# A decoder layer on one core: the first guess of each inverse root as a power on GpSimd

**Profile.** One profiled execution on the slowest core, in us unless ns is written; L12 is line 12 of the kernel. 1 busy time (PEld: TensorE's weight loads), 2 busy tenths in 40 slices (PEclk: granted clock), 3 DMA queues, 4 the chain that ended last, 5 costly groups with the idle time before them and its releaser, 6 DMA issues.

```text
span 197.7 us, 4294 instructions
## 1 busy us (share of the span) xinstructions
PE 185.3 (94%) x1292; PEld 141.2 (71%) x1292; DVE 154.0 (78%) x360; ACT 107.9 (55%) x439; POOL 123.6 (63%) x181
## 2 busy tenths in 40 slices
PE   7999999999999999899799999899999999999960
PEld 7758676667777777566455566466999998989950
DVE  0347556678888888997996999999799984997874
ACT  3056998999999988861024000044344872645530
POOL 2023246548585859696759999998455467747540
PEclk9999999999999999999999999999999999999997
DMA  4699800040000002401112323320000000101011
GB/s 129 181 321 381 324 2 27 12 128 2 3 0 5 0 0 51 167 27 56 53 57 76 100 91 89 96 80 27 0 3 0 0 5 2 55 0 38 18 53 53
DMA packets 10804, 13.40 MB, mean 68 GB/s; under 512 B 1536, under 2 KB 9856, under 8 KB 10400
## 3 DMA queue, kind: packets, MB, share of 16 engines
q1 hardware_dynamic: 10176, 12.96, 20.5%
q10 hardware_dynamic: 608, 0.20, 0.4%
HBM read 12.10 MB, written 1.05 MB: 67 GB/s over the span
## 4 chain that ended last, share of the span: by engine, by line
PE 32%; DVE 8%; issue 4%; POOL 4%; DVEq 2%; ACT 1%; POOLq 0%; ACTq 0%
PE bank L1116 9%; PE bank L1240 5%; PE bank L1117 5%; PE bank L1242 5%; PE bank L1241 5%; POOL hT_lo L581 2%; DVE z L753 2%; DVE x_sb L938 1%; POOL x2T_lo L574 1%; DVE stats L635 1%; DVEq L633 1%; PE bank L1214 1%; PE bank L1218 1%; DVE x_sb L858 1%; DVE vT L762 1%
## 5 line engine op out<-in xcount | busy, mean ns | idle before, releaser
L277 ACT ACTIVATE probs<-bank,bound 128x128 f32<-128x128 f32 x128 | 45.6, 381 | 5.8 <-DVE bound L696 5.1
L431 POOL TENSOR_TENSOR kM<-kT,const_sb 128x512 f32<-128x512 f32 x15 | 15.8, 1054 | 29.6 <-ACT kT L269 29.6
L1116 PE MATMUL bank<-kv,toep_sb 128*128 128x512 f32 x64 | 33.1, 598 | 1.0 <-DVE z L753 0.8
L477 POOL TENSOR_TENSOR kv<-vT,ctx_c 128x512 f32<-128x512 f32 (+1 forms) x32 | 33.5, 1072 | 0.1
L581 POOL TENSOR_TENSOR hT_lo<-probs,hT_hi 128x256 fp32r<-128x256 f32 x32 | 24.0, 760 | 14.5 <-PE bank L1242 7.4
L696 DVE TENSOR_REDUCE bound<-bank 128x4 f32<-128x512 f32 x32 | 20.6, 686 | 14.1 <-PE bank L1052 14.1
L938 DVE SCALAR_TENSOR_TENSOR x_sb<-bank,weight,x_sb 128x256 f32<-128x256 f32 x62 | 26.2, 476 | 5.3 <-PE bank L1242 5.3
L277 ACT ACTIVATION_READ_ACCUMULATOR probs<-bank,bound 128x1 f32 x128 | 28.1, 220 | 0.0
L1117 PEld LDWEIGHTS bank<-kv,toep_sb 128*128 128x128 f32 x64 | 12.2, 190 | 15.3 <-issue 15.3
L383 ACT ACTIVATE probs<-bank 128x256 f32<-128x256 f32 x32 | 12.2, 382 | 19.3 <-PE bank L1242 19.2
L753 DVE TENSOR_TENSOR z<-bank,ctx_c 128x512 f32<-128x512 f32 x32 | 21.2, 682 | 1.7 <-PE bank L1117 1.0
(11 more groups left out here) (116 smaller groups left out, 421.8 us busy)
## 6 DMA issues: line engine op xcount, KB each, us to landing
toep_sb<-in_toep SPq DMA_DIRECT2D x32, 128.0 KB, 2.0
ffn_sb<-in_ffnT SPq DMA_DIRECT2D x2, 1024.0 KB, 8.7
xT_sb<-in_xT SPq DMA_DIRECT2D x8, 128.0 KB, 5.1
x_sb<-in_x SPq DMA_DIRECT2D x1, 1024.0 KB, 8.4
ctx_r<-in_ctx_rows SPq DMA_DIRECT2D x1, 1024.0 KB, 10.6
ctx_c<-in_ctx_cols SPq DMA_DIRECT2D x1, 1024.0 KB, 10.8
out<-x SPq DMA_DIRECT2D x7, 128.0 KB, 1.7
w_sb<-in_WT SPq DMA_DIRECT2D x2, 256.0 KB, 3.9
```

The source lines that it names most:

```text
L277: ins = nc.scalar.activation(probs[:, c, t, r * S:(r + 1) * S], ps_heads[c][t][:, r * S:(r + 1) * S], ACT.Exp, bias=bound[:, c, t, r:r + 1 ...
L477: nc.gpsimd.tensor_tensor(kv[:, slot].rearrange("p (m j i) -> p m j i", i=CH, j=CH), at(vT).unsqueeze(2).to_broadcast(shape), at(ctx_c).un ...
L1116: mm(ps_conv[slot][:], near, kv[:, slot], start=True, stop=False)
```

**Old kernel.**

| what | value |
|---|---|
| time, median of 3 (lowest to highest) | 199.74 us (199.65 to 200.05) |
| profiled execution, its time | 199.66 us |
| its span | 197.7 us |
| PE busy | 185.3 us (94%) |
| DVE busy | 154.0 us (78%) |
| POOL busy | 123.6 us (63%) |
| ACT busy | 107.9 us (55%) |

**Reference program.**

```python
def _layernorm(x, axis=-1, eps=1e-05):
    m = jnp.mean(x, axis=axis, keepdims=True)
    v = jnp.var(x, axis=axis, keepdims=True)
    return (x - m) / jnp.sqrt(v + eps)
...
    x = _layernorm(x + _L0_attn_ref(x, L0_attn_Wq, ...), axis=-1)
    x = _layernorm(x + _L0_xattn_ref(x, L0_xattn_k, fside_S2_0, ctx_2048, ctx_2048, 8), axis=-1)
    x = _layernorm(x + _L0_ffn_ref(x, L0_ffn_wg, L0_ffn_w1, L0_ffn_w2), axis=-1)
```

**Modification.** ACT no longer takes logarithm and exponential for the roots. POOL multiplies `nw_h` by -2 into `spread_now` and raises it to the power -0.5 into `rstd`. In the 12 calls with a Newton step on POOL this stands right ahead of that step; for the two others it stands after split 6 of the first pair and after the last split.

```diff
+        spread_now = sb("spread_now", [S, HB])
+        minus_half = sb("minus_half", [S, HB])
...
-            def log_variance(call, n, at=0):
-                act.wait_ge(var_ready, call + 1)
-                nc.scalar.activation(logs[:, at:at + n], nw_h[:, at:at + n], ACT.Ln, scale=-2.0).then_inc(logged, 1)
-            def guess_root(call, n, at=0):
-                act.wait_ge(logged, call + 1)
-                nc.scalar.activation(rstd[:, at:at + n], logs[:, at:at + n], ACT.Exp, scale=-0.5).then_inc(guessed, 1)
...
+            nc.gpsimd.memset(minus_half[:], -0.5).then_inc(cleared, 1)
...
+            def guess_root(call, n, at=0):
+                cols = slice(at, at + n)
+                pool.wait_ge(var_ready, call + 1)
+                nc.gpsimd.tensor_scalar(spread_now[:, cols], nw_h[:, cols], -2.0, None, ALU.mult).then_inc(spread_ready, 1)
+                pool.wait_ge(spread_ready, call + 1)
+                nc.gpsimd.tensor_tensor(rstd[:, cols], spread_now[:, cols], minus_half[:, cols], ALU.pow).then_inc(guessed, 1)
...
             def inverse_root(call):
+                guess_root(call, 1)
                 pool.wait_ge(guessed, call + 1)
...
             def inverse_roots(call, at, n):
+                guess_root(call, n)
                 pool.wait_ge(guessed, call + 1)
...
                 split_hidden(e, e, e < HID_BUFS)
+                if e == 6:
+                    guess_root(B + 1, HB)
...
                     final_offsets(p - 1)
+            guess_root(B + B // 2 + 1, 2, 2)
```

More of the change, by code:

```diff
@@ L48 @@
 LAST_ROOT_AT = 5
-GUESS_AT = 5
 WARM = 6
@@ L114, in program @@
         rstd = sb("rstd", [S, HB])
-        logs = sb("logs", [S, HB])
+        spread_now = sb("spread_now", [S, HB])
+        minus_half = sb("minus_half", [S, HB])
         three_halves = sb("three_halves", [S, HB])
@@ L179, in program @@
         x1_summed, x1_ready = sem("x1_summed"), sem("x1_ready")
-        var_ready, logged, guessed, newton = sem("var_ready"), sem("logged"), sem("guessed"), sem("newton")
+        var_ready, spread_ready, guessed, newton = sem("var_ready"), sem("spread_ready"), sem("guessed"), sem("newton")
         offset_mult, offset_ready, offset_here = sem("offset_mult"), sem("offset_ready"), sem("offset_here")
@@ L326, in _ @@
                         vT_out(b - 3)
-                    log_variance(b - 2, 1)
-                    guess_root(b - 2, 1)
                 if c == 1 and 2 <= b < 2 + W_PARTS // 2:
@@ L332, in _ @@
                     weights_hi(b - 2, 0)
-            log_variance(B - 2, 1)
-            guess_root(B - 2, 1)
             vT_out(B - 3)
             vT_out(B - 2)
-            log_variance(B - 1, 1)
-            guess_root(B - 1, 1)
             vT_out(B - 1)
@@ L344, in _ @@
                 weights_hi(part, 1)
-            log_variance(B, HB)
-            guess_root(B, HB)
             def x2_norm(n):
@@ L391, in _ @@
             relu(E, 0)
-            log_variance(B + 1, HB)
-            guess_root(B + 1, HB)
             relu(E + 1, 1)
@@ L399, in _ @@
             x2T_out(1)
-            log_variance(B + 2, 2)
-            guess_root(B + 2, 2)
             for k in range(E + 5, E * B // 2):
-                if k % E == GUESS_AT and k > E + GUESS_AT:
-                    log_variance(B + 1 + k // E, 2)
-                    guess_root(B + 1 + k // E, 2)
                 relu(k, k % E)
@@ L411, in _ @@
             final_norm(B // 2 - 2)
-            log_variance(B + B // 2 + 1, 2, 2)
-            guess_root(B + B // 2 + 1, 2, 2)
             act.wait_ge(last_ready, 2)
@@ L1304, in _ @@
                        ).then_inc(expert_done, 1)
-CLEARED = 3
+CLEARED = 4
 GATE_SHIFTED = 3
```

**After the run.** Slower: a run takes 2.3% more time than it did.

The changed kernel takes 205.16 us (median of 4, 203.26 to 205.22) where the kernel before takes 199.90 us beside it (199.65 to 201.12). The ratio is 1.0226, with a 95% interval of 1.0167 to 1.0285: slower, by 3.3 to 5.7 us, and whether by more than 2% is open. The forecast of 200.9 us and its range up to 203.3 us are both too low.

What follows compares the result with a forecast made beforehand. TensorE was taken as busy almost throughout the expert stage; -0.4 - 0.5 + 0.6 + 0.3 + 0.6 + 0.15 = +0.75 us, some +1.2 us with a 0.4 us power, gave 200.9 us, range 199.5 to 203.3.

Steps and rivals of the forecast that it cites:

- the pair roots: Expert-stage roots between two splits of the hidden rows: +0.6 us at 187.32, +0.3 us near 179, +0.6 us near 167.
- The price of a power: POOL's power had no row; a two-column product of 0.20 us was its lower bound, 0.4 us used for the forecast.
- a power of a microsecond: Case of a much longer power on POOL: the kernel would take about 203 us.
- The tail: Last root, where POOL's multiplication and power replace 0.47 us of ACT in the chain: +0.15 us.
- Attention: Attention's roots: POOL idles over a microsecond waiting for each guess, so the added work costs nothing there.
- The gain on ACT: Removing ACT's logarithm and exponential gives TensorE back 0.4 us at one place and about 0.5 us at another.
- the pair ahead of the second x2 transposes: ACT's two root instructions at 160.77, ahead of a relu the gate rows wait for behind POOL: 0.4 us back.
- the wait of 2.08 us: ACT stands still for a variance ahead of 175.22, its relu comes late, TensorE loses about 0.5 us: a gain.
- the prediction's +0.75: Sum of the gains on ACT and the costs on POOL, in us, with the power at its lower bound.

Runs made afterwards that it cites:

- the changed kernel again: The changed kernel run once more with no edit; 204.83 us (203.09 to 205.65), ratio 1.0211 to the kernel before.

**Why the prediction was wrong.**

The direction was right, the size was not: the forecast said +1.2 us over 199.74 us, with 203.3 us (+3.6 us) as the end of its range, and the runs show 4.7 us from the first root on (5.3 us between the medians). The main cause of the slowdown is the length of POOL's power. It takes 0.57, 0.71 and 1.04 us for one, two and four columns where a product takes 0.2 us; with a cheap addition in its place, in the same order and with the same hand-overs, the kernel took 163.8 us from the first variance on instead of 167.3 us (162.6 us before the change), which is three quarters of the loss. In what follows a split is POOL's subtraction of a rounded tile of hidden rows that TensorE's next expert matmuls wait for, and the pair roots are the three two-column roots that POOL makes between two splits in the expert stage.

- **The price of a power was the first term that failed.** The prediction took the nearest row, a product of 0.20 us, as a lower bound, and made its forecast with 0.4 us. It was 0.71 us at the pair roots and the last one. At the four exposed places (the three pair roots and the last root) this is some 0.3 us each beyond the forecast, about 1.2 us. This alone would have left the time near 202.5 us (199.74 and 2.75 us), within the range. The forecast did say what a power of a microsecond would give, some 203 us, but gave it too little weight. Its own addition was also off by a little: 0.75 us and three times 0.2 us make 1.35 us, not 1.2. The Trainium skill (GPSIMD Engine Reference, "3.1 Elementwise — side-by-side cycle accounting") puts a GpSimd `tensor_tensor` at about 2.6 cycles an element, the pace at which its one read port takes two inputs. The trace does not agree for a power: it costs about 0.16 us for each further column, where a product of four columns is 0.007 us longer than one of one.
- **Two roots were not priced at all, and they carry the time out of the range.** The prediction put a price on the roots of attention, the pair roots and the last one, and passed over the two four-column roots. The root at the end of the convolution cost 0.8 us: POOL's next product for the convolution came so late that TensorE stood idle for 0.59 us. The root that DVE refines in the first expert pair cost 1.0 us, by a second effect: held up by the power, POOL did three splits without a gap while DVE refined the root, and three small DVE instructions, 0.48, 0.16 and 0.16 us before, took 0.66 us each beside them. With only these two roots back on ACT both steps disappeared (1.8 us by the first expert pair), and 1.3 us of it reached the end, half a microsecond having been lost again over a stretch at half clock.
- **The pair roots were rightly placed and too small.** A step of 0.6 us was forecast behind two of them and 0.3 us behind the other. The splits behind them lie 1.4, 1.1 and 1.1 us further behind. The order was as described: the power stands between two splits, and TensorE waits for the second. With its multiplication and hand-overs it puts 1.10 us between them where the forecast had at least 0.6 us, and at the last pair root TensorE's wait grew from 0.28 to 1.37 us.
- **The tail was forecast at 0.15 us** and measured 0.63 us, again the power.
- **Attention was right.** It was said to cost nothing, since POOL idles there for over a microsecond a root. With the power in attention alone the kernel took 199.76 us at a ratio of 0.9975 (0.9931 to 1.0018), 0.2 us over the kernel before by the profile.
- **The gain on ACT was about right.** It was put at 0.4 us for the pair ahead of the second x2 transposes and 0.5 us for the wait of 2.08 us. The changed kernel catches up 0.31 and 0.81 us at these places. With useless instructions kept on ACT in the old places the wait returned (2.25 us, and some 0.6 us of it reached TensorE), both gains were gone at their places, and the kernel was 1.4 us slower: 0.8 us of this arose at the wait, and the other 0.6 us stood at split 20 already, behind a stretch at half clock that may have part in it.
- **The sum.** With the power at 0.71 us, 0.5 us above the lower bound at four places, the prediction's +0.75 becomes +2.75 us; the two unpriced roots add 0.8 and 1.0 us: 4.5 us, near the 4.7 us measured. That these parts add up so well is partly luck. So corrected, the pair roots add 3.0 us and the gains take off 0.9 us; measured were 3.5 and 1.4 us, and 0.3 us of the gains has no known cause.
- **Open:** why four of the altered kernels had a stretch of some 3 us at half clock (0.50) near 167 us in their profiles, and the kernel before and the changed one had not. TensorE was idle for 0.2 to 0.4 us some 2 us ahead of it, but so it was in the others. It need not be a matter of the kernel: other executions of the kernel before, which have no profile, took some 201.3 instead of 199.7 us at a mean granted clock of 0.986 to 0.988 instead of 0.993 to 0.996, and one such stretch would lower it by 0.009 (an estimate: its shortfall of 1.7 us, out of 197.7 us). No run tried it.

**What to carry to other kernels.**

Before an operation is moved to another engine, price that very operation there, at each of its widths: the row of a neighbour with the same shape is no bound from above, and where none is to be had, the range must hold several times the neighbour. Then go through *every* call and ask what stands behind it on the new engine, with its slack: here eight calls of fourteen were free, and two that nobody had looked at made 1.8 of 4.7 us. An engine that is held up also works off its queue in one piece afterwards, and small instructions of another engine can slow down beside it at just that time, as DVE's did here from 0.16 to 0.66 us.

**What the runs showed of the hardware.**

- POOL's power of float32: 574 ns for one column, 714 ns for two, 1044 ns for four, on 128 partitions, within 4 ns in every run that has them; addition and product 191 to 202 ns for the same shapes.
- DVE instructions on four columns took 0.16 us alone and up to 0.66 us while POOL subtracted 128x256 tiles end to end. The three slow ones of the changed kernel ended at 155.07, 155.77 and 156.46 us, within 0.03 us of the ends of the three splits. With the pair roots and the last root back on ACT, the third began at 154.99 us, just between two splits, and took 0.16 us. The same shows on others: ahead of the second half's gate weights three DVE instructions took 0.85, 0.50 and 0.62 us beside POOL's splits before the change. After it they took 0.43 us beside POOL's small products, 0.17 us at the end of a split and 0.19 us between two. A reduction and a reciprocal of DVE inside a split took their usual 0.19 and 0.18 us. POOL slows down too: beside DVE instructions of 0.43 us two of its products took 0.25 and 0.38 instead of 0.20 us. By the Trainium skill (GPSIMD Engine Reference, "2. Architecture") GpSimd's read and write port to SBUF are shared with VectorE; the traces agree in that some of DVE's instructions grow beside POOL's splits, by 0.3 to 0.5 us each, and others do not.
- The start varies by itself: the first variance came between 33.8 and 35.9 us in executions of one and the same kernel. In the profile of the changed kernel the first four score matmuls took 1.97 us together, in the one before 1.13 us, both at a granted clock of 1.00.
- TensorE's granted clock fell to 0.50 (1.2 of 2.4 GHz) in the middle of continuous work, for some 3 us near 167 us, in four of the kernels; matmuls went from 11 to 6 or 7 a microsecond there. In two other profiles, of the changed kernel again and of the kernel with the power in attention alone, such a stretch lies ahead of the first variance (near 8 us and near 15 us).
